# The scan stage of a recurrence: a residual copy behind the sigmoids, the exponential's table asked for early, the newer term's exponential first

## The chip, the cores and the metric

The kernel runs on one core of one Trainium2 chip. The metric is the device time of one execution in microseconds; the time of a kernel is the median of its runs. The profile is one further execution, recorded by the hardware profiler; its instructions are given in microseconds from the start of its span.

## The reference

Four sublayers follow one another on x of shape (2, 1024, 128), each as `x = x + layernorm(f(layernorm(x)))`: a block with a recurrence over time (time mix and channel mix), a gated recurrence over the batch, an attention with 16 heads, and a mixture of 8 experts of which each token takes 2. The change lies in the first, in the time mix. After a projection to k, v and r it does, channel by channel, over the 1024 steps of time:

```python
def step(carry, kv):
    aa, bb, pp = carry
    kk, vv = kv
    p = jnp.maximum(pp, u + kk)
    e1 = jnp.exp(pp - p)
    e2 = jnp.exp(u + kk - p)
    y = (e1 * aa + e2 * vv) / (e1 + e2)
    p2 = jnp.maximum(pp + w, w + kk)
    e1u = jnp.exp(pp + w - p2)
    e2u = jnp.exp(w + kk - p2)
    aa = e1u * aa + e2u * vv
    bb = e1u + e2u
    pp = p2 + jnp.log(bb)
    return ((aa, bb, pp), y)
...
x1 = x + jax.nn.sigmoid(r) * wkv
```

## The kernel before, in words

All tensors of the first sublayers stay in the on-chip memory, 128 channels on the 128 partitions, 1024 steps of time along the free dimension, one tile for each of the two batches (index `b`). Each engine has a program of its own, written out by hand in one function; the engines run in that order and wait on named semaphores. `st.sync()` lets VectorE wait until all of its own earlier instructions have written.

The recurrence is turned into scans that VectorE does in one instruction each, over 1024 steps:

- L640 scans the running maximum MM; L643 and L645 form the differences DD and their negative part EA and signal `d_ready`.
- ScalarE forms the positive part EB (L983, Relu), and then the exponentials of EA (L984, the older term's factor) and of -EB (L986, the newer term's factor), and signals `ab_exp`.
- L649 scans the denominator SS and signals `s_ready`; ScalarE takes its logarithm (L990) and signals `log_s`.
- L653 and L655 form new differences (`z_ready`); ScalarE again does Relu and two exponentials (L993, L994, L996) and signals `e_exp`.
- VectorE multiplies EB by v (L659, needs only the newer term's exponential), scans AA (L661, needs both), subtracts v (L663), and then, for each batch, L668, L670 and L673 apply the sigmoid SG (L1000) and the gate SR and signal `y_ready`.
- TensorE transposes the result (L1158), VectorE adds it to the residual XN in four chunks (L685), normalises it (L541), and TensorE transposes it again. Then the channel mix begins (L597 and L604 on VectorE, L1199 to L1216 on TensorE).

XN is written by `residual(b)`, eight activations of 128 x 128 (L962) for each batch, on ScalarE. `residual(0)` stands at the start of ScalarE's program, `residual(1)` between the first pair of exponentials and the logarithms; it signals `xn_ready1`, for which L685 waits ahead of its third chunk.

ScalarE's functions lie in tables. The compiler puts a load (ACT_TABLE_LOAD) ahead of an activation whose table is not the one loaded; a Relu or an Identity needs none of its own. The loads stand in the profile with the line of the activation behind them.

Later stages that the prediction names: the channel mix (from 82 us on), the gated recurrence, and the attention, whose long loop (L1311, L1363 and L1350 on TensorE, L1082 on ScalarE, L786 on VectorE) runs from about 204 to 570 us.

Of the kernel before, what the change touches and what calls it, by code (L numbers as in the profile page):

```python
# [6 lines left out]
ACT = mybir.ActivationFunctionType  # L7
# [7 lines left out]
P = 128  # L15
# [53 lines left out]
def sandwich_kernel(nc, x_in, wt_in, vec_in, rows_in, cos_in, sin_in, wg_in, wu_in, wd_in, wrt_in, out):  # L69
    ctx = ExitStack()  # L70
    with ctx:
        def sb(name, shape, dt=F32):
            return ctx.enter_context(nc.sbuf_tensor(name, shape, dt))
# [3 lines left out]
        def S(name):  # L77

            if name not in sems:
                sems[name] = ctx.enter_context(nc.semaphore(name))  # L80
            return sems[name]
# [8 lines left out]
        VEC = sb("VEC", [P, len(VECS)])  # L90
        ROW = sb("ROW", [P, len(ROWS) * P])
        OMV = sb("OMV", [P, 1])
        BR = CT[:, 0:len(ROWS) * P]
        BST = sb("BST", [P, len(ROWS) * P], BF16)
        R3 = sb("R3", [P, P], BF16)
# [27 lines left out]
        def blk(name):  # L123
            k = BLOCKS.index(name)
            return WT[:, k * P:(k + 1) * P]

        def vec(name):
            k = VECS.index(name)
            return VEC[:, k:k + 1]
# [9 lines left out]
        def arena(kib, n, dt=F32):  # L139
            v = ARENA[:, kib * 256:kib * 256 + n]  # L140
            return v
# [5 lines left out]
        EA = [arena(32 + 4 * b, T) for b in range(B)]  # L147
        EB = [arena(40 + 4 * b, T) for b in range(B)]
# [70 lines left out]
        PPOS = arena(77, 2 * NT * E).rearrange("p (n e) -> p n e", e=E)  # L219
        EXC = arena(78, NSP * E).rearrange("p (t e) -> p t e", e=E)  # L220
        NE, _, TEC, OFF = (ARENA[:, 80 * 256 + k * E:80 * 256 + (k + 1) * E] for k in range(4))
        NEI = ARENA[:, 80 * 256 + 4 * E:80 * 256 + 5 * E].bitcast(I32)
        small = [ARENA[:, 81 * 256 + k * NSP:81 * 256 + (k + 1) * NSP] for k in range(12)]
# [279 lines left out]
        def _(dve):  # L503
# [150 lines left out]
                st.sync()  # L654
                dve.tensor_scalar(EA[b], DD[b], 0.0, None, ALU.min).then_inc(S(f"z_ready{b}"), 1)  # L655
            for b in range(B):
                dve.wait_ge(S(f"e_exp{b}"), 1)
                dve.wait_ge(S("kvr_evacuated"), 6 * b + 5)
                st(dve.tensor_tensor(EB[b], EB[b], Vc[b], ALU.mult))  # L659
                st.sync()  # L660
                st(dve.tensor_tensor_scan(AA[b][:, 1:], EA[b], EB[b], 0.0, ALU.mult, ALU.add))  # L661
                st.sync()
                st(dve.tensor_tensor(EA[b], AA[b][:, 0:T], Vc[b], ALU.subtract))  # L663
# [40 lines left out]
            st.sync()  # L704
            st(dve.tensor_tensor(BR[:, :], ROW[:, :], BST[:, :], ALU.subtract))
            st.sync()
            for lo in (32, 64):
                st(dve.tensor_copy(BST[lo:lo + 32, :], BR[lo:lo + 32, :]))
            st.sync()
            st(dve.tensor_tensor(BR[64:96, :], BR[64:96, :], BST[64:96, :], ALU.subtract))  # L710
            st.sync()
            st(dve.tensor_copy(BST[64:96, :], BR[64:96, :]))
            dve.tensor_copy(R3[:, :], blk("rows3")).then_inc(S("biases_ready"), 1)
# [244 lines left out]
        def _(act):  # L958
            def residual(b):

                for i in range(b * TB, (b + 1) * TB):
                    ins = act.activation(XN[:, i, :], X[:, i, :], ACT.Identity, bias=NMR[:, i:i + 1],  # L962
                                         scale=RSB[:, 0, i:i + 1])
                ins.then_inc(S(f"xn_ready{b}"), 1)
# [3 lines left out]
            for c in range(NCH):  # L968
                b, q = c // QPB, c % QPB
# [5 lines left out]
            for n in range(12):  # L975
                b, q, kind = n // 6, n % 6 // 3, n % 3
                act.wait_ge(S("kvr_filled"), n + 1)
                dst = (Kc, Vc, SR)[kind][b][:, q * CH:(q + 1) * CH]
                act.activation(dst, bank[(4 + n) % 8][:, :], ACT.Sigmoid if kind == 2 else ACT.Identity)\
                   .then_inc(S("kvr_evacuated"), 1)  # L980
            for b in range(B):
                act.wait_ge(S(f"d_ready{b}"), 1)
                act.activation(EB[b], DD[b], ACT.Relu).then_inc(S("past_gaps"), 1)  # L983
                act.activation(EA[b], EA[b], ACT.Exp)  # L984
                act.wait_ge(S("past_gaps"), b + 1)
                act.activation(EB[b], EB[b], ACT.Exp, scale=-1.0).then_inc(S(f"ab_exp{b}"), 1)  # L986
            residual(1)
            for b in range(B):
                act.wait_ge(S(f"s_ready{b}"), 1)
                act.activation(Kc[b], SS[b][:, 0:T], ACT.Ln).then_inc(S(f"log_s{b}"), 1)  # L990
            for b in range(B):
                act.wait_ge(S(f"z_ready{b}"), 1)
                act.activation(EB[b], DD[b], ACT.Relu).then_inc(S("past_gaps"), 1)  # L993
                act.activation(EA[b], EA[b], ACT.Exp)  # L994
                act.wait_ge(S("past_gaps"), B + b + 1)
                act.activation(EB[b], EB[b], ACT.Exp, scale=-1.0).then_inc(S(f"e_exp{b}"), 1)  # L996
            act.mul(OMV[:, 0:1], vec("u"), -1.0).then_inc(S("minus_u"), 1)
            act.wait_ge(S("minus_u"), 1)
            for b in range(B):
                act.activation(SG[b], DD[b], ACT.Sigmoid, bias=OMV[:, 0:1]).then_inc(S(f"sig_z{b}"), 1)  # L1000
            for c in range(NCH):
                b, q = c // QPB, c % QPB
                act.wait_ge(S("xb_transposed"), c + 1)
                act.activation(XS[:, b, 1 + q * CH:1 + (q + 1) * CH], bank[4 + c][:, :], ACT.Identity,
                               bias=vec("b2"), scale=vec("g2")).then_inc(S("xb_evacuated"), 1)
# [130 lines left out]
            for s in range(NS + 1):  # L1136
# [5 lines left out]
                if s >= 1:  # L1142
# [4 lines left out]
                    if t == 0:  # L1147
                        act.wait_ge(S("slot_weights"), 1)
                    act.activation(YG[t % NX], bank[6 + t % 2][:, 0:P], ACT.Identity,  # L1149
                                   scale=SLOTW[:, t:t + 1]).then_inc(S("tile_scaled"), 1)  # L1150
# [377 lines left out]
```

## Time and profile before

| | |
|---|---|
| median of 3 runs | 763.32 us (761.14 to 765.21) |
| profiled execution | 761.76 us |
| its span, first to last instruction | 759.9 us |
| mean granted clock of TensorE | 0.869 |
| TensorE matmuls busy | 565.1 us (74%) |
| VectorE busy | 581.7 us (77%) |
| ScalarE busy | 413.4 us (54%) |
| GpSimd busy | 133.8 us (18%) |

The busy shares are means over stages that have different limits. The stage of the change lies in the first tenth of the span; the engine's instructions in order of time are given below. Where a row ends in square brackets, the engine stood idle for so long before it, and behind the arrow is what it waited for. Activations that follow one another closely overlap a little: their starts are nearer than their durations.

### The profile page before, as it was taken

Reading aid. Unit: us, or ns where it says so; the run is one execution under the profiler, and the core shown is the slowest. Engines: PE = TensorE matmul, PEld = TensorE weight load, DVE = VectorE, ACT = ScalarE, POOL = GpSimd, SP = SyncE. Lnnn points to the kernel's source line nnn. Section 1 sums busy time; section 2 is a strip of 40 time slices with the busy share of each in tenths; the row PEclk is TensorE's granted clock in tenths of the full one; section 3 lists DMA queues with packets and bytes.
Section 4 is the critical chain, followed back from the end, with each engine's and each line's share of the span. In section 5 each row is a group of like instructions: output and inputs, shape, how many; then the busy total and the mean of one; then the engine's idle time right before and its main releaser. Section 6 shows DMA issues by size and latency. Waiting matters only on the chain.

```text
span 759.9 us, 10794 instructions
## 1 busy us (share of the span) xinstructions
PE 565.1 (74%) x3479; PEld 257.3 (34%) x3479; DVE 581.7 (77%) x1228; ACT 413.4 (54%) x793; POOL 133.8 (18%) x197
## 2 busy tenths in 40 slices
PE   2502796817789999999999999999883326999840
PEld 1201574414312222222222222222323326988840
DVE  7969859478698988898988889888356585655537
ACT  3790652212407888888888888888871101433310
POOL 2000000003800000000000000000000036777740
PEclk9855898968857999999999999999996557999985
DMA  9200000001730020202001010200000001112243
GB/s 352 115 0 0 1 1 0 1 0 66 233 117 1 2 43 2 44 2 42 2 9 37 2 42 2 43 2 2 2 28 0 28 1 35 53 51 54 51 114 86
DMA packets 27288, 31.65 MB, mean 42 GB/s; under 512 B 3969, under 2 KB 23553, under 8 KB 26721
## 3 DMA queue, kind: packets, MB, share of 16 engines
q1 hardware_dynamic: 24736, 25.84, 11.4%
q0 software_dynamic: 2496, 5.12, 2.6%
q8 instruction: 29, 0.48, 0.3%
q14 instruction: 27, 0.21, 0.1%
HBM read 19.81 MB, written 10.94 MB: 40 GB/s over the span
## 4 chain that ended last, share of the span: by engine, by line
PE 51%; DVE 17%; ACT 6%; POOL 5%; issue 5%; DMA 3%; SPq 1%; ACTq 0%; POOLq 0%; DVEq 0%
PE bank L1363 17%; PE banks L1350 10%; PE bank L1311 9%; ACT ARENA L1082 4%; DVE MX L786 3%; POOL moe_out L498 3%; POOL ARENA L493 2%; PE bank L1429 2%; PE banks L1435 2%; PE bank L1446 2%; DVE TM L541 2%; DVE X L579 1%; PE bank L1320 1%; ACT XS L1107 1%; DVE ARENA L885 1%
## 5 line engine op out<-in xcount | busy, mean ns | idle before, releaser
L786 DVE TENSOR_REDUCE MX<-banks 128x1 f32<-128x1024 f32 x256 | 300.6, 1216 | 37.0 <-PE banks L1350 34.4
L1082 ACT ACTIVATE ARENA<-bank 128x512 f32<-128x512 f32 x512 | 268.6, 602 | 52.4 <-PE bank L1311 51.4
L1311 PE MATMUL bank<-ARENA,KS 51*128 51x512 bf16 x512 | 173.0, 386 | 7.8 <-ACT ARENA L1082 6.9
L1350 PE MATMUL banks<-KS,ARENA 48*128 48x512 bf16 x512 | 151.0, 403 | 5.6 <-DVE MX L786 4.5
L1363 PE MATMUL bank<-ARENA 128*9 128x512 f32 x1024 | 134.7, 598 | 10.9 <-ACT XS L1107 10.2
L1350 PEld LDWEIGHTS banks<-KS,ARENA 48*128 48x128 bf16 x512 | 31.7, 95 | 147.7 <-DVE MX L786 127.4
L1311 PEld LDWEIGHTS bank<-ARENA,KS 51*128 51x128 bf16 x512 | 46.0, 94 | 79.2 <-ACT ARENA L1082 58.5
L462 POOL TENSOR_TENSOR XN<-XS,RDEN 128x128 f32<-128x128 f32 x16 | 6.5, 406 | 300.0 <-PE bank L1311 263.7
L1141 ACT ACTIVATE ARENA<-bank 128x384 f32<-128x384 f32 x39 | 19.2, 491 | 46.3 <-PE bank L1429 46.3
L493 POOL DMA_INDIRECT ARENA<-moe_in,GIX x39 | 39.6, 1014 | 22.5 <-DVE GIX L913 10.9
L498 POOL DMA_INDIRECT moe_out<-ARENA,SIX x39 | 38.8, 996 | 14.6 <-issue 10.7
L1149 ACT ACTIVATE ARENA<-bank,ARENA 128x128 f32<-128x128 f32 x39 | 14.3, 368 | 48.9 <-PE bank L1446 48.9
L935 DVE COPY ARENA<-bank 128x128 f32<-128x128 f32 x39 | 11.4, 292 | 37.7 <-PE bank L1420 37.7
L1446 PE MATMUL bank<-WD,ARENA 128*128 x234 | 34.4, 283 | 4.7 <-issue 4.4
L1158 PE MATMUL bank<-WT,TM 128*128 128x128 f32 x40 | 9.7, 412 | 33.7 <-DVE TM L541 27.7
L1429 PE MATMUL bank<-ARENA 128*128 128x128 f32 x234 | 34.1, 284 | 0.8 <-DVE ARENA L935 0.8
L1435 PE MATMUL banks<-ARENA 128*128 128x128 f32 x234 | 33.6, 281 | 0.0
L1446 PEld LDWEIGHTS bank<-WD,ARENA 128*128 128x128 f32 x234 | 29.1, 191 | 8.6 <-issue 8.5
L1158 PE MATMUL banks<-WT,TM 128*128 128x128 f32 x40 | 8.8, 374 | 30.6 <-DVE TM L541 30.6
L1429 PEld LDWEIGHTS bank<-ARENA 128*128 128x128 f32 x234 | 30.5, 199 | 1.5 <-DVE ARENA L935 1.5
L1435 PEld LDWEIGHTS banks<-ARENA 128*128 128x128 f32 x234 | 30.5, 199 | 0.0
L1363 PEld LDWEIGHTS bank<-ARENA 128*9 128x9 f32 x1024 | 15.6, 88 | 43.0 <-issue 26.5
(266 smaller groups left out, 716.1 us busy)
## 6 DMA issues: line engine op xcount, KB each, us to landing
KS<-k_stacks SPq DMA_DIRECT2D x16, 192.0 KB, 3.4
ARENA<-q_stacks SPq DMA_DIRECT2D x32, 96.0 KB, 3.6
k_stacks<-ARENA SPq DMA_DIRECT2D x8, 256.0 KB, 2.9
ARENA<-moe_out SPq DMA_DIRECT2D x8, 256.0 KB, 5.1
WD<-in_wd SPq DMA_DIRECT2D x1, 1536.0 KB, 18.7
q_stacks<-ARENA SPq DMA_DIRECT2D x4, 384.0 KB, 3.0
WG<-in_wg SPq DMA_DIRECT2D x1, 1408.0 KB, 13.4
WU<-in_wu SPq DMA_DIRECT2D x1, 1408.0 KB, 16.3
```

Source lines behind the costliest of these rows:

```text
L493: pool.indirect_dma_start(XG[s % NX], None, XD, bass.IndirectOffsetOnAxis(GIX[:, s:s + 1], 0))\
L498: pool.indirect_dma_start(YD, bass.IndirectOffsetOnAxis(SIX[:, t:t + 1], 0), YG[t % NX], None)\
L786: dve.tensor_reduce(MX[:, rnd % 2, side, m:m + 1], PS[pair % 2], AXX, ALU.max, negate=True)\
L1082: ins = act.activation(PT[u % NPT], o[:, :], ACT.Exp, scale=SCALE)
L1141: act.activation(SL[s % 2], bank[s % 2][:, 0:FIP], ACT.Silu).then_inc(S("silu_done"), 1)
L1158: ins = pe.transpose(dst[:, j * P:(j + 1) * P], src(c * TPC + j), ident)
L1311: ins = pe.matmul(o[:, :], KS[row:row + MROW + 3, g % 2, slot, kt * P:(kt + 1) * P], QS[row:row + MROW + 3, g % 2, rnd % QPB, slot, :], st ...
L1350: ins = pe.matmul(PS[pair % 2][:, kk * CH:(kk + 1) * CH], QS[rows, g % 2, half, slot, t * P:(t + 1) * P], KS[rows, g % 2, slot, kk * CH:(k ...
L1363: ins = pe.matmul(bank[7][32 * j:32 * j + VW, :], VS[:, g // NG * TB + kt, g % NG * HG + j, :], PT[(HG * k + j) % NPT], start=kt == 0, sto ...
L1429: ins = pe.matmul(bank[s % 2][:, js], EG[s % 2][:, js], XC[s % 2], start=True, stop=True)
L1435: ins = pe.matmul(bank[2 + s % 2][:, js], EU[s % 2][:, js], XC[s % 2], start=True, stop=True)
L1446: ins = pe.matmul(bank[6 + t % 2][:, 0:P], HT[t % 2][:, j * P:(j + 1) * P], WD[:, :, :, :].rearrange("p e j c -> p (e j c)")[:, bass.ds(e ...
```

## The change

Four things are done on ScalarE, one on VectorE.

- `residual(1)` is moved from ahead of the logarithms to behind the sigmoids.
- A helper `load_exp` is added: an exponential of one element for each partition, into a new tile IDLE that nobody reads. It is called ahead of the first pair of exponentials and again behind the logarithms.
- In the second pair, the newer term's exponential (of EB) comes ahead of the older term's (of EA).
- Instead of one signal `e_exp` behind both there are two, `new_exp` and `old_exp`.
- VectorE waits for `new_exp` ahead of L659 and for `old_exp` ahead of L661.

```diff
+        IDLE = sb("IDLE", [P, 1])
...
             for b in range(B):
-                dve.wait_ge(S(f"e_exp{b}"), 1)
+                dve.wait_ge(S(f"new_exp{b}"), 1)
                 dve.wait_ge(S("kvr_evacuated"), 6 * b + 5)
                 st(dve.tensor_tensor(EB[b], EB[b], Vc[b], ALU.mult))
+                dve.wait_ge(S(f"old_exp{b}"), 1)
                 st.sync()
                 st(dve.tensor_tensor_scan(AA[b][:, 1:], EA[b], EB[b], 0.0, ALU.mult, ALU.add))
...
+            def load_exp():
+
+                act.activation(IDLE[:, 0:1], vec("u"), ACT.Exp, scale=0.0)
+
+            load_exp()
             for b in range(B):
                 act.wait_ge(S(f"d_ready{b}"), 1)
                 act.activation(EB[b], DD[b], ACT.Relu).then_inc(S("past_gaps"), 1)
                 act.activation(EA[b], EA[b], ACT.Exp)
                 act.wait_ge(S("past_gaps"), b + 1)
                 act.activation(EB[b], EB[b], ACT.Exp, scale=-1.0).then_inc(S(f"ab_exp{b}"), 1)
-            residual(1)
             for b in range(B):
                 act.wait_ge(S(f"s_ready{b}"), 1)
                 act.activation(Kc[b], SS[b][:, 0:T], ACT.Ln).then_inc(S(f"log_s{b}"), 1)
+            load_exp()
             for b in range(B):
                 act.wait_ge(S(f"z_ready{b}"), 1)
                 act.activation(EB[b], DD[b], ACT.Relu).then_inc(S("past_gaps"), 1)
-                act.activation(EA[b], EA[b], ACT.Exp)
                 act.wait_ge(S("past_gaps"), B + b + 1)
-                act.activation(EB[b], EB[b], ACT.Exp, scale=-1.0).then_inc(S(f"e_exp{b}"), 1)
+                act.activation(EB[b], EB[b], ACT.Exp, scale=-1.0).then_inc(S(f"new_exp{b}"), 1)
+                act.activation(EA[b], EA[b], ACT.Exp).then_inc(S(f"old_exp{b}"), 1)
             act.mul(OMV[:, 0:1], vec("u"), -1.0).then_inc(S("minus_u"), 1)
             act.wait_ge(S("minus_u"), 1)
             for b in range(B):
                 act.activation(SG[b], DD[b], ACT.Sigmoid, bias=OMV[:, 0:1]).then_inc(S(f"sig_z{b}"), 1)
+            residual(1)
```

## Rows read from the trace of the kernel before

**Rows 1.** Stretches: length, busy of PE, PEld, DVE, ACT, POOL, PEclk, DMA share, GB/s.

```profile
27.60:51.00 23.40, 2.46 (x10) 1.12 (x8) 16.67 (x14) 19.70 (x26) 0.00 (x0) 0.58 0.00 0
51.00:81.80 30.80, 6.90 (x28) 5.28 (x28) 29.69 (x77) 7.92 (x9) 0.00 (x0) 0.50 0.00 0
...
204.00:237.00 33.00, 29.13 (x80) 4.61 (x80) 30.70 (x27) 9.36 (x17) 5.78 (x9) 0.53 0.33 102
```

**Rows 2.** The chain that ended last, its first piece: start, length, what.

```profile
83.92 0.04 issue
```

**Rows 3.** ScalarE in order of time: start, us (of a merged row from first to last), instruction.

```profile
31.91 1.06 ACT L983 ACTIVATE ARENA<-ARENA 128x1024 f32<-128x1024 f32 x1 [2.01 <-DVE ARENA L645]
32.99 1.28 ACT L984 ACT_TABLE_LOAD   x1
...
36.19 1.04 ACT L983 ACTIVATE ARENA<-ARENA 128x1024 f32<-128x1024 f32 x1
...
38.08 1.04 ACT L986 ACTIVATE ARENA<-ARENA 128x1024 f32<-128x1024 f32 x1
39.03 3.17 ACT L962 ACTIVATE XN<-X,NMR,RSB 128x128 f32<-128x128 f32 x8
42.22 1.28 ACT L990 ACT_TABLE_LOAD   x1
43.51 2.00 ACT L990 ACTIVATE ARENA<-ARENA 128x1024 f32<-128x1024 f32 x2
46.59 1.06 ACT L993 ACTIVATE ARENA<-ARENA 128x1024 f32<-128x1024 f32 x1 [1.07 <-DVE ARENA L655]
47.66 1.28 ACT L994 ACT_TABLE_LOAD   x1
...
49.92 1.04 ACT L996 ACTIVATE ARENA<-ARENA 128x1024 f32<-128x1024 f32 x1
...
53.70 0.19 ACT L997 ACTIVATE OMV<-VEC 128x1 f32<-128x1 f32 x1
...
55.20 2.19 ACT L1000 ACTIVATE ARENA<-ARENA,OMV 128x1024 f32<-128x1024 f32 x2
```

**Rows 4.** VectorE in order of time, the same columns.

```profile
36.32 2.29 DVE L649 TENSOR_TENSOR_SCAN ARENA<-ARENA 128x1024 f32<-128x1024 f32 x1 [0.25 <-ACT ARENA L986]
39.16 2.29 DVE L649 TENSOR_TENSOR_SCAN ARENA<-ARENA 128x1024 f32<-128x1024 f32 x1 [0.54 <-ACT ARENA L986]
44.60 1.23 DVE L653 TENSOR_TENSOR ARENA<-ARENA 128x1024 f32<-128x1024 f32 x1 [3.15 <-ACT ARENA L990]
...
50.99 1.23 DVE L659 TENSOR_TENSOR ARENA<-ARENA 128x1024 f32<-128x1024 f32 x1 [2.57 <-ACT ARENA L996]
52.25 2.29 DVE L661 TENSOR_TENSOR_SCAN ARENA<-ARENA 128x1024 f32<-128x1024 f32 x1
...
55.72 1.22 DVE L659 TENSOR_TENSOR ARENA<-ARENA 128x1024 f32<-128x1024 f32 x1
...
61.88 1.22 DVE L670 TENSOR_TENSOR ARENA<-ARENA 128x1024 f32<-128x1024 f32 x1
63.21 1.23 DVE L673 TENSOR_TENSOR ARENA<-ARENA 128x1024 f32<-128x1024 f32 x1
...
69.44 1.47 DVE L685 TENSOR_TENSOR XN<-XN,banks 128x512 f32<-128x512 f32 x2
```

**Rows 5.** ScalarE in the channel mix: a Relu and the Square that reads it.

```profile
85.12 0.60 ACT L1012 ACTIVATE ARENA<-bank 128x512 f32<-128x512 f32 x1 [1.42 <-PE bank L1199]
85.75 0.63 ACT L1016 ACTIVATE ARENA<-ARENA 128x512 f32<-128x512 f32 x1
```

**Rows 6.** TensorE in the attention's loop, in order of time: groups of eight L1363.

```profile
233.09 1.89 PE L1363 MATMUL bank<-ARENA 128*9 128x512 f32 x8
...
236.53 1.04 PE L1363 MATMUL bank<-ARENA 128*9 128x512 f32 x8
...
239.15 1.05 PE L1363 MATMUL bank<-ARENA 128*9 128x512 f32 x8
```

## Prediction, made blind

> **What bounds the kernel now.** The change touches one short stage, the recurrence of the first attention block, so I read the profile in four steps. First the busy time by stretch [rows 1]. In the first stretch, 27.60 to 51.00 us, neither VectorE (16.67 us busy of 23.40) nor ScalarE (19.70 us) is full: they hand work to one another and each stands while the other works. In the next stretch, 51.00 to 81.80 us, VectorE is busy 29.69 of 30.80 us, and what it does there is a fixed sequence. Second the chain that ended last [rows 2]: it is followed back only to 83.92 us, the first matmul of the channel mix, so for the time ahead of that I follow the engines. Third and fourth the instructions of ScalarE and of VectorE in order of time [rows 3, 4]. VectorE waits for ScalarE twice for long: 3.15 us ahead of L653 (for the logarithm L990) and 2.57 us ahead of L659 (for the exponential L996). From L659 at 50.99 us on it doesn't wait again until the channel mix. So the number to find is when L659 of the first batch can start, and what is added behind it.
>
> **The scans (first early request of the table).** ScalarE stands idle for 2.01 us ahead of L983 at 31.91 [rows 3], so the new load (1.28 us) and the one-element exponential (priced as L997, also one element by 128: 0.19 us) take about 1.50 us of an idle stretch that begins at 29.90. They cost nothing; without that cover they would cost 1.5 us of ScalarE. The load at 32.99 disappears. The gain is small, because VectorE is the later one here: it comes free at 36.07 (36.32 less 0.25 idle) [rows 4], and before that the second batch's differences aren't ready either. ScalarE's Relu of the second batch can then start at 36.10 rather than 36.19, and its two exponentials and the scan L649 follow at the same spacing. I take 0.07 us: last exponential ended at 39.05 (was 38.08 + 1.04 = 39.12), second scan ended at 41.38 (was 41.45).
>
> **The logarithms (the residual moved).** Now eight activations of L962 stand ahead of the logarithm, 39.03 to 42.20, then a load at 42.22, then L990 at 43.51, though the first scan had ended at 38.61 [rows 3, 4]. Without them the load runs 39.07 to 40.35 and the first logarithm 40.36 to 41.42 (1.06 after a gap). VectorE started L653 at 44.60, 0.03 us behind the end of L990 (43.51 + 1.06); with the same hand-over it starts at 41.46: **3.14 us earlier**. VectorE itself is free at 41.38, so ScalarE is still the later of the two. The second logarithm waits for the second scan, 41.41 to 42.46.
>
> **The second pair of exponentials.** Before, L659 followed L653 by 50.99 - 44.60 = 6.39 us: differences, Relu (L993 at 46.59, which is 1.99 us after L653), load at 47.66, exponential of EA, exponential of EB from 49.92 to 50.96. Now the load follows the second logarithm at once: 42.48 to 43.76, and the small exponential 43.77 to 43.96. The first Relu would be ready at 41.46 + 1.99 = 43.45, so it is held until 43.87 (activations back to back start 0.09 to 0.10 us before the one ahead has ended), and ends at 44.91. The newer term's exponential stands directly behind the Relu that it reads. A self-wait like this is seen in the channel mix, where L1016 starts 0.03 us behind the end of L1012 [rows 5]; so 44.94 to 46.00, and L659 at 46.03. That is 4.57 us behind L653 instead of 6.39: **1.82 us**. Of this 0.95 is the exchanged order (one exponential fewer in front). The early request gives 0.87: without it the Relu would run 43.45 to 44.51, the load to 45.81, the exponential to 46.88. EA's exponential, 45.91 to 46.95, ends before VectorE's multiplication does at 47.26, so the scan doesn't wait for it.
>
> At this place two rules of the Trainium skill speak. The trace has a load in front of L994, behind a logarithm [rows 3]. The page "ScalarE: Activation LUTs", section "Table sets: the hidden batching unit", says that one set holds both the logarithm and the exponential, so that going from one to the other needs no second load; by that the early request behind the logarithms would buy none of the 0.87 us, and the sum would be 3.9 us instead of 4.8. The same page, section "What ACT_TABLE_LOAD costs", has 1283 ns for the load, as here, but a drain of 1380 ns beside it; the trace shows none (L990 starts 0.01 us behind the load, and the load 0.02 us behind L962).
>
> **What is added.** VectorE has one wait more ahead of the scan L661, for the older term. Where it already passes two waits, the gap is wider: L673 starts at 63.21, 0.11 us after L670 ended (61.88 + 1.22), while L661 with one wait starts 0.03 after L659 [rows 4]. So 0.07 to 0.08 us for each batch, **0.15 us** back. From below it could be 0, from above a wait that is truly open; ScalarE has 0.3 us to spare for the first batch. For the second batch the new exponentials run 46.86 to 49.94, and L659 needs them at 55.72 - 4.9 = 50.8: 1.8 us to spare for the newer, more for the older.
>
> **What is moved.** The residual's eight activations (3.17 us) now follow the sigmoids. Counting on from 49.94: L997, load, two sigmoids (2.19), so about 53.5 [rows 3]; VectorE wants the first sigmoid only behind its second L663, about 55.7. The residual ends near 56.7; its first reader is the third L685, which goes from the row at 69.44 to 64.6 [rows 4]. Cover of 8 us, and ScalarE has nothing else there. Were the cover gone, it would cost up to 3.17 us. These instructions issue no DMA, and SP's and POOL's queues are not passed. Number of loads: one less at L984 and L994 each, one more at each request.
>
> **Sum.** 3.14 + 1.82 - 0.15 = 4.81 us at L673, and everything up to the channel mix follows VectorE without a gap, so it is kept. Profiled execution: 761.76 - 4.81 = 756.95, with a span of 755.1 (759.9 before). The median of the runs shown is 763.32, 1.56 above that execution, so **758.5 us**, 0.63% less. The three runs shown spread over 4.1 us; 0.5% (3.8 us) is about what a measurement of this kernel can tell from no change, so the gain stands only 1 us beyond it.
>
> **Rivals.**
> 1. The early request buys nothing: the exponential is in the set already loaded, or the load goes elsewhere. Only 3.94 us are left: 759.4. Against it: a load stands before L994 today, directly behind its Relu, that is, at the place of its first user. Chance 0.07.
> 2. Changing the table is dearer once it stands right behind work than where it had an idle stretch. It would be paid twice on the path, for the logarithm and for the exponential. I price it by the only duration that the rows have: a load that takes twice its 1.28 us at both places leaves 4.81 - 2.56 = 2.25 us: 761.1. (With the drain that the Trainium skill gives in "ScalarE: Activation LUTs", section "What ACT_TABLE_LOAD costs", it would be 4.81 - 2.76 = 2.05 us.) Against it, [rows 3] has a load directly behind L962 with 0.02 us. Chance 0.03.
> 3. The gain doesn't reach the end: a later stage waits for something that isn't earlier. Then 763.3. For it: the chain can't be read ahead of 83.92. Against it: VectorE's work has no gap from 50.99 on, and the long loads of weights are over by then (no bytes move in the stretch from 27.60 to 81.80 [rows 1]). Chance 0.06.
> 4. Slower: TensorE's granted clock. In the stretch from 204 to 237 us it is at half (1.2 GHz, granted clock 0.53 as a mean), though TensorE is busy [rows 1]. Around 236 it rises, and the groups of eight L1363 go from 3.44 us apart (233.09 to 236.53) to 2.62, at 2.4 GHz [rows 6]. When it rises need not move with the work. Each microsecond spent at half clock in that loop loses 0.24 us (1 - 2.62/3.44), so the gain is gone after 20 us more at half clock, and the kernel is slower by over 0.5% after 36 us more. Chance 0.06, 0.04 of it past that point. The same mechanism in small, a rise a few microseconds sooner or later at any of the stages, is in the range: it works both ways.
>
> **How the numbers follow.** The forecast has 0.78, the rivals 0.07, 0.03, 0.06 and 0.06. With an error of some 1.3 us on a median (a third of the runs' spread), the forecast gives "faster by over 0.5%" (below 759.5) in 78 of 100, rival 1 in half of its cases: 0.61 + 0.03 = 0.64. Slower by over 0.5%: 0.04 and 0.01 for chance, 0.05. The rest, 0.31, within 0.5%. The range for 8 in 10: downward 2.3 us for the clock and the spread, 756.2; upward to rival 2, 761.2.
>
> **What the new profile would show.** A load near 29.9 and none between L983 and L984; the residual behind the sigmoids, near 53.5; a load directly behind the first stage's last exponential near 39.1; L653 at 41.5; Relu behind a one-element exponential near 43.9; L659 at 46.0; the scan 0.1 us behind L659; the first L1199 at 79.1 instead of 83.96. If L659 is at 46.9, the request bought nothing; if L653 is past 42.5, loads are dearer; if all this is right and the time isn't, the gain went later, and the stage to look at is that of 204 to 237 us. The prediction is wrong if VectorE shows idle time after L659, or if the loop after 237 us starts less than 4 us earlier.

## The result and the profile after

The changed kernel has a median of 758.12 us (six runs, 756.23 to 759.89) against 763.39 us (six runs of the kernel before on the same chip, 761.14 to 765.21). The ratio is 0.9932, with a 95% interval of 0.9909 to 0.9955: 5.3 us less, where 4.81 were forecast (758.5). In a second comparison it was 757.38 against 761.89 us, ratio 0.9941 (0.9920 to 0.9962), 4.5 us. The profiled execution took 759.18 us with a span of 757.4, which is 2.6 us under the one profiled before, not 5; the last part of this section says where the difference lies.

All line numbers move by one to eight: L640 is now L641, L653 L654, L659 L660, L661 L663, L962 L964, L996 L1002, L1199 L1207, L1363 L1371.

ScalarE after, in order of time (start, us, instruction), which answers to [rows 3]:

```profile
29.88 1.28 ACT L985 ACT_TABLE_LOAD   x1
31.18 0.20 ACT L985 ACTIVATE IDLE<-VEC 128x1 f32<-128x1 f32 x1
31.89 1.06 ACT L990 ACTIVATE ARENA<-ARENA 128x1024 f32<-128x1024 f32 x1 [0.51 <-DVE ARENA L646]
...
36.07 1.06 ACT L990 ACTIVATE ARENA<-ARENA 128x1024 f32<-128x1024 f32 x1 [1.24 <-DVE ARENA L646]
...
39.04 1.28 ACT L996 ACT_TABLE_LOAD   x1
40.33 2.10 ACT L996 ACTIVATE ARENA<-ARENA 128x1024 f32<-128x1024 f32 x2
42.46 1.28 ACT L985 ACT_TABLE_LOAD   x1
43.75 0.20 ACT L985 ACTIVATE IDLE<-VEC 128x1 f32<-128x1 f32 x1
43.86 1.04 ACT L1000 ACTIVATE ARENA<-ARENA 128x1024 f32<-128x1024 f32 x1
44.93 1.06 ACT L1002 ACTIVATE ARENA<-ARENA 128x1024 f32<-128x1024 f32 x1
...
50.02 1.28 ACT L1007 ACT_TABLE_LOAD   x1
51.32 2.19 ACT L1007 ACTIVATE ARENA<-ARENA,OMV 128x1024 f32<-128x1024 f32 x2
53.41 3.17 ACT L964 ACTIVATE XN<-X,NMR,RSB 128x128 f32<-128x128 f32 x8
```

The reader is to see that every load now stands where the engine had nothing else to do or directly behind the last user of the table before: at 29.88 in the idle stretch, at 39.04 behind the last exponential (the residual used to stand there), at 42.46 behind the second logarithm. The fourth load, for the sigmoids, stands where it stood. The residual comes last, at 53.41.

VectorE after, the same columns, which answers to [rows 4]:

```profile
35.95 2.29 DVE L650 TENSOR_TENSOR_SCAN ARENA<-ARENA 128x1024 f32<-128x1024 f32 x1
39.05 2.29 DVE L650 TENSOR_TENSOR_SCAN ARENA<-ARENA 128x1024 f32<-128x1024 f32 x1 [0.81 <-ACT ARENA L993]
41.42 1.23 DVE L654 TENSOR_TENSOR ARENA<-ARENA 128x1024 f32<-128x1024 f32 x1
...
46.02 1.23 DVE L660 TENSOR_TENSOR ARENA<-ARENA 128x1024 f32<-128x1024 f32 x1 [0.78 <-ACT ARENA L1002]
47.35 2.29 DVE L663 TENSOR_TENSOR_SCAN ARENA<-ARENA 128x1024 f32<-128x1024 f32 x1
...
64.61 1.47 DVE L687 TENSOR_TENSOR XN<-XN,banks 128x512 f32<-128x512 f32 x2
```

The wait of 3.15 us ahead of the new differences is gone (L654 at 41.42 instead of 44.60), that of 2.57 us ahead of the multiplication is 0.78 (46.02 instead of 50.99), and the third chunk of the residual is taken at 64.61 instead of 69.44. VectorE's busy time between the first multiplication and the channel mix is that of before, with 1.2 us idle in 31 (second row below; columns as in [rows 1]):

```profile
27.60:46.02 18.42, 2.43 (x10) 1.13 (x8) 16.54 (x13) 16.04 (x19) 0.00 (x0) 0.69 0.00 0
46.02:76.95 30.93, 6.87 (x28) 5.29 (x28) 29.68 (x77) 12.04 (x18) 0.00 (x0) 0.50 0.00 0
```

So the channel mix starts at 79.14 instead of 83.96 [rows 2]: 4.82 us earlier, forecast 4.81. From there on executions differ. TensorE after, in this execution, in order of time:

```profile
79.14 3.50 PE L1207 MATMUL bank<-ARENA,WT 128*128 128x512 f32 x4 [0.93 <-DVE ARENA L605]
82.48 1.88 PE L1207 MATMUL banks<-ARENA,WT 128*128 128x512 f32 x4
```

and the same kernel in the second comparison:

```profile
78.94 1.98 PE L1207 MATMUL bank<-ARENA,WT 128*128 128x512 f32 x4 [1.17 <-DVE ARENA L605]
80.76 1.88 PE L1207 MATMUL banks<-ARENA,WT 128*128 128x512 f32 x4
```

The first four matmuls take 3.50 us in the one and 1.98 in the other. In the first the granted clock is at half (0.50) up to 82 us, in the second it rose in the transposes before 78 us (0.65 in the stretch 76 to 78, 1.00 from 78 on). Before, the rise fell between 82 and 83 us, just ahead of this stage. That is 1.5 us, and it isn't the only such place. The start of the first instruction of each stage in the profiled executions (the last column: the start of the last addition, L572):

| kernel | channel mix | maxima (L786) | attention's output (L1391) | experts (L1429) | last addition |
|---|---|---|---|---|---|
| before | 84.0 | 202.0 | 570.2 | 633.0 | 755.1 |
| changed | 79.1 | 199.8 | 568.6 | 632.6 | 752.5 |
| changed, again | 78.9 | 198.4 | 567.3 | 628.5 | 750.1 |

From the maxima to the attention's output it is 368.2, 368.9 and 368.9 us. Between the channel mix and the maxima it is 118.0, 120.6 and 119.4; from the attention's output to the experts 62.9, 63.9 and 61.2; there too the granted clock differs (from 572 to 576 us it is 0.50 in the first of the two changed executions and 1.00 in the second). From the experts to the last addition it is 122.0, 119.9 and 121.6. One profile alone would have said 2.6 us, another 5.0.

### The profile page after: what moved, and what is told of

Same layout as the page of the kernel before. It is cut to its first block, busy times and chain, and to the rows that moved or that the text cites. A ratio compares the mean times of both kernels' runs of the same rounds, so it can differ in the third digit from the quotient of the medians.

```text
span 757.4 us, 10798 instructions
## 1 busy us (share of the span) xinstructions
PE 567.7 (75%) x3479; PEld 257.2 (34%) x3479; DVE 582.5 (77%) x1228; ACT 414.0 (55%) x795; POOL 133.6 (18%) x197
## 4 chain that ended last, share of the span: by engine, by line
PE 52%; DVE 17%; ACT 6%; POOL 6%; issue 5%; DMA 3%; SPq 1%; ACTq 0%; POOLq 0%; DVEq 0%
PE bank L1371 17%; PE banks L1358 10%; PE bank L1319 9%; ACT ARENA L1090 4%; DVE MX L788 3%; POOL moe_out L499 3%; POOL ARENA L494 3%; PE bank L1437 2%; DVE TM L542 2%; PE banks L1443 1%; PE bank L1454 1%; PE bank L1328 1%; DVE X L580 1%; ACT XS L1115 1%; DVE ARENA L887 1%
## 5 line engine op out<-in xcount | busy, mean ns | idle before, releaser
L1371 PE MATMUL bank<-ARENA 128*9 128x512 f32 x1024 | 135.3, 601 | 10.9 <-ACT XS L1115 10.2
L1371 PEld LDWEIGHTS bank<-ARENA 128*9 128x9 f32 x1024 | 15.7, 89 | 43.1 <-issue 27.0
```

The source lines that it names most:

```text
L1371: ins = pe.matmul(bank[7][32 * j:32 * j + VW, :], VS[:, g // NG * TB + kt, g % NG * HG + j, :], PT[(HG * k + j) % NPT], start=kt == 0, sto ...
```

## The experiments

Each kernel is compared with the kernel before on the same chip. In the text below, "at the channel mix" is the start of the first matmul of L1199 (before: 83.96), which is what the stage of the change can be read by with an error of 0.1 to 0.2 us; the time of the whole has a spread of some 4 us within each kernel. Part of that error is that the recurrence itself starts at slightly different times: its first scan, L640 (L641), is at 27.61 before and at 27.58 in the changed kernel, 27.36 in its second profile, and between 27.48 and 27.55 in the four experiments that follow. Where hundredths matter, times are counted from there.

**The residual put back** (`residual_back`), all else as changed:

```diff
+            residual(1)
             for b in range(B):
                 act.wait_ge(S(f"s_ready{b}"), 1)
...
                 act.activation(SG[b], DD[b], ACT.Sigmoid, bias=OMV[:, 0:1]).then_inc(S(f"sig_z{b}"), 1)
-            residual(1)
```

> The changed kernel with the second residual back ahead of the logarithms; both early requests, the exchanged order and the two signals stay. If the sum of hand-overs holds, the logarithm starts again near 43.5 us, L654 at 44.6, and L660 4.6 us behind it, at 49.2: 1.7 us less than the kernel before (761.7, ratio 0.998), first matmul of the channel mix at 82.2. If the gain came from the early requests and not from the moved residual, the time stays at 758 (0.993). If the moved residual is worth less than its 3.17 us because the logarithm's load waits for something else, L654 comes earlier than 44.6.

Measured: 758.96 against 762.42 us, ratio 0.9949 (0.9924 to 0.9973). ScalarE and then VectorE, in order of time:

```profile
38.83 3.17 ACT L964 ACTIVATE XN<-X,NMR,RSB 128x128 f32<-128x128 f32 x8
42.02 1.28 ACT L997 ACT_TABLE_LOAD   x1
43.31 2.00 ACT L997 ACTIVATE ARENA<-ARENA 128x1024 f32<-128x1024 f32 x2
...
44.40 1.23 DVE L654 TENSOR_TENSOR ARENA<-ARENA 128x1024 f32<-128x1024 f32 x1 [3.15 <-ACT ARENA L997]
48.90 1.23 DVE L660 TENSOR_TENSOR ARENA<-ARENA 128x1024 f32<-128x1024 f32 x1 [0.68 <-ACT ARENA L1003]
```

The wait of 3.15 us is back to the hundredth, and L660 follows L654 by 4.50 us (expected 4.6). The channel mix starts at 82.02, 1.9 us earlier than before and 2.9 later than the changed kernel: the moved residual is worth some 3 us of the 4.8. The whole is 3.5 us under the kernel before, more than the 1.7 expected, and the ratio expected (0.998) lies just outside the interval; the time of the whole alone could not have told this from the rival that the residual is worth nothing (0.993). More on that below.

**Without the early requests** (`no_request`): both calls of `load_exp` are taken out.

```diff
-            load_exp()
...
-            load_exp()
```

> The changed kernel without the two early one-element exponentials. By the sum: L654 still at 41.5, but the load stands between the Relu and the newer term's exponential, so L660 goes from 46.0 to 46.9, and the time is 0.9 us more than the changed kernel, 3.9 less than before (759.5, ratio 0.995). If the early request buys nothing, L660 stays at 46.0. The first request should be worth under 0.1 us, since VectorE is the later one at the first scan.

Measured: 758.06 us, ratio 0.9943 (0.9920 to 0.9965).

```profile
43.44 1.06 ACT L998 ACTIVATE ARENA<-ARENA 128x1024 f32<-128x1024 f32 x1 [0.97 <-DVE ARENA L656]
44.51 1.28 ACT L1000 ACT_TABLE_LOAD   x1
45.81 1.06 ACT L1000 ACTIVATE ARENA<-ARENA 128x1024 f32<-128x1024 f32 x1
...
46.90 1.23 DVE L660 TENSOR_TENSOR ARENA<-ARENA 128x1024 f32<-128x1024 f32 x1 [1.63 <-ACT ARENA L1000]
```

The load stands between the Relu and its exponential again, and L660 is at 46.90 rather than 46.02; the channel mix starts at 80.02, 0.9 us later than in the changed kernel. L654 is at 41.45 against 41.42. Counted from the first scan of the recurrence (27.53 here, 27.58 there), the second L650 starts after 11.55 us here, as in the kernel before (39.16 less 27.61) and in `residual_only`, and after 11.47 or 11.48 in the changed kernel, `residual_back` and `old_order`, which have the early load: the first request is worth 0.07 to 0.08 us. The distance from L654 to L660 is 5.45 us against 4.60: the second request is worth 0.85. The first rival is out.

**The old order of the two exponentials** (`old_order`):

```diff
+                act.activation(EA[b], EA[b], ACT.Exp).then_inc(S(f"old_exp{b}"), 1)
                 act.wait_ge(S("past_gaps"), B + b + 1)
                 act.activation(EB[b], EB[b], ACT.Exp, scale=-1.0).then_inc(S(f"new_exp{b}"), 1)
-                act.activation(EA[b], EA[b], ACT.Exp).then_inc(S(f"old_exp{b}"), 1)
```

> The changed kernel with the older term's exponential first again, each with its own signal. By the sum L660 goes from 46.0 to 46.8 (an exponential of 0.95 us in front, less the 0.12 us of the self-wait that it hides), and the time is 0.8 us more than the changed kernel (ratio to before 0.995). A rival: the scan, not the multiplication, sets the pace, since it needs both terms; then the order is worth nothing and L663 stays at 47.35.

Measured: 758.47 us, ratio 0.9939 (0.9916 to 0.9962). VectorE:

```profile
46.77 1.22 DVE L660 TENSOR_TENSOR ARENA<-ARENA 128x1024 f32<-128x1024 f32 x1 [1.58 <-ACT ARENA L1003]
48.10 2.29 DVE L663 TENSOR_TENSOR_SCAN ARENA<-ARENA 128x1024 f32<-128x1024 f32 x1
```

L660 is 0.75 us later than in the changed kernel and the scan with it (48.10 against 47.35); the channel mix starts at 79.89. Behind L654, which is at 41.38 here, L660 comes after 5.39 us instead of 4.60, so the order is worth 0.79. The multiplication sets the pace, as forecast.

**The residual alone** (`residual_only`): the kernel before, with `residual(1)` behind the sigmoids and nothing else changed.

> The kernel before with only the residual moved behind the sigmoids. By the sum L653 starts at 41.5 rather than 44.6 and L659 6.4 us behind it, at 47.9: 3.1 us less than before (760.2, ratio 0.996). If this part is the whole of the change, 758.1 (0.993); if residual copies late hold VectorE in the third L685, less than 3.1 and idle time ahead of L685.

Measured: 757.19 us, ratio 0.9923 (0.9897 to 0.9949).

```profile
41.47 1.23 DVE L653 TENSOR_TENSOR ARENA<-ARENA 128x1024 f32<-128x1024 f32 x1
...
47.86 1.23 DVE L659 TENSOR_TENSOR ARENA<-ARENA 128x1024 f32<-128x1024 f32 x1 [2.57 <-ACT ARENA L995]
49.12 2.29 DVE L661 TENSOR_TENSOR_SCAN ARENA<-ARENA 128x1024 f32<-128x1024 f32 x1
```

The stage does what the sum says to 0.03 us: L653 at 41.47, L659 at 47.86 with its 2.57 us of waiting, the channel mix at 80.84, 3.1 us earlier than before. L659 follows L653 by 6.39 us, in `no_request` L660 follows L654 by 5.45, and between these two only the order of the exponentials differs, and with it the wait for the older one: without the early load the order is worth 0.94 us. But the whole is 5.2 us under the kernel before, and 3.1 (0.9959) is outside the interval. By its median alone this run would bear out the rival that the residual is all of the change (0.993); the stage shows that it isn't.

For these four kernels, compared with the same runs of before, the stage gives 1.9, 3.9, 4.1 and 3.1 us, the medians 3.5, 4.4, 4.0 and 5.2. The order of the medians isn't that of the stage. The medians rest on six to eight runs each that spread over 3 to 4.5 us. In the profiled execution of `residual_only` it is 61.3 us from L1391 to L1429, against 62.9 before and 63.1 for two of its neighbours: a place at which executions of one kernel also differ (63.9 and 61.2 in the two of the changed kernel).

The surplus goes with TensorE's clock. The mean granted clock over the executions is 0.870 before, 0.873 with the residual put back, 0.871 without the requests, 0.872 in the old order and 0.876 with the residual alone. Within one kernel, too, the executions with the higher clock are the shorter ones: over all 130 executions on record in these comparisons, each taken from the mean of its kernel, 0.4 us less for each 0.001. Carried to 0.870 with that, the means lie 2.2, 3.9, 3.6 and 2.9 us under the kernel before, near the stage's 1.9, 3.9, 4.1 and 3.1. This is an estimate from a correlation, good to about 1 us, since less of a stage at half clock raises the mean by itself. Why the clock was granted higher in the kernel with the residual alone stays open.

**The changed kernel again, and with eight more additions on VectorE** (`after_again`, `delay8`):

```diff
+            for _ in range(8):
+                st.sync()
+                st(dve.tensor_tensor(MM[0][:, 1:], Vc[0], Vc[1], ALU.add))
             dve.wait_ge(S("uc0_ready"), 1)
```

> The changed kernel as it is, on the chip of the following runs: again 4.8 us under the kernel before, ratio 0.9937; the first matmul of the channel mix at 79.1 in its profile. Where the clock of TensorE rises in that stage is left to the run: the first four L1207 take 2.0 us after the rise and 3.5 us ahead of it.

> The changed kernel with eight more additions of VectorE (128 x 1024, 1.22 us and a self-wait of 0.04 us each) behind the last product of the scan stage, 10.1 us together; nothing is computed otherwise. If the stage is passed on one to one to the end (the forecast's step), the time is 10.1 us above the changed kernel: 768.2, ratio to before 1.007. If something later holds the end (third rival), less; if a later stage runs in step with a clock that doesn't move with the work, the difference is off by one or two microseconds either way.

Measured: 757.38 us (ratio 0.9941, 0.9920 to 0.9962) and 766.79 us (1.0063, 1.0041 to 1.0084). The row of the additions:

```profile
63.26 10.05 DVE L680 TENSOR_TENSOR ARENA<-ARENA 128x1024 f32<-128x1024 f32 x8
```

The additions take 10.05 us, the channel mix starts at 88.8 instead of 78.9, 9.9 us later, and the whole is 9.4 us longer. Against the kernel before, the channel mix is 4.9 us later and the whole 4.9 us longer. A stage that comes later by so much is passed on nearly one to one, and nothing later holds the end: the third rival is out for shifts of this size.

**Ten constant matmuls in TensorE's idle time** (`warm10`), between the two rounds of transposes:

```diff
                     transposes(lambda i: EB[b][:, (i - b * TB) * P:(i - b * TB + 1) * P], QPB * b + q,
                                bank[QPB * b + q], "y_transposed")
+            for _ in range(10):
+                pe.matmul(bank[7][:, :], blk("wr"), WT[:, 0:CH], start=True, stop=True)
```

> The changed kernel with ten more matmuls of TensorE (128 x 512, float32, constants, into a bank that is overwritten later) in its idle time between the two rounds of transposes of this stage, about 65 to 73 us. If the clock rises in that work, the transposes and the first matmuls of the channel mix run at the full clock: L1207's first four in 2.0 rather than 3.5 us, and L1224 begins at about 87.7 rather than 89.4; up to 1.7 us less than an execution with the late rise, and nothing less than one with the early rise, so 0.5 to 1 us on the median. If the rise comes no earlier, the same time; if the matmuls hold the transposes up, more.

Measured: 756.59 us, ratio 0.9936 (0.9914 to 0.9958), 0.8 us under the changed kernel of the same comparison, from which it can't be told. Busy times and clock by stretch (columns as in [rows 1]):

```profile
64.00:68.00 4.00, 4.00 (x10) 2.29 (x9) 3.86 (x14) 0.00 (x0) 0.00 (x0) 0.50 0.00 0
68.00:72.00 4.00, 4.00 (x10) 1.71 (x9) 3.67 (x30) 0.00 (x0) 0.00 (x0) 0.99 0.00 0
```

The clock is at full from about 68 us, and stays so into the channel mix. The matmuls end at 75.27, though, and the transposes that could begin near 73.8 begin at 75.10; at full clock they catch up, and the first L1209 is at 78.94 with 1.98 us for four, as in the lucky execution above. In this profile the first maximum comes at 195.7, 2.7 us ahead of the changed kernel's second one, and as much is lost again from L1391 to L1429 (63.9 against 61.2).

**One wait ahead of the scan** (`one_wait`, one run):

```diff
-                st(dve.tensor_tensor(EB[b], EB[b], Vc[b], ALU.mult))
-                dve.wait_ge(S(f"old_exp{b}"), 1)
-                st.sync()
+                dve.tensor_tensor(EB[b], EB[b], Vc[b], ALU.mult).then_inc(S(f"scan_in{b}"), 1)
+                dve.wait_ge(S(f"scan_in{b}"), 2)
```

with ScalarE's older exponential counting up `scan_in` as well.

> The changed kernel with one semaphore for both of the things that the scan L663 waits for (the multiplication and the older term's exponential both count it up), so that VectorE passes one wait ahead of the scan rather than two. By the price of 0.07 to 0.08 us for a wait already open, the scan starts 0.03 us behind the multiplication rather than 0.10, and L687 0.15 us earlier. If the gap of 0.10 us is that of the scan itself, it stays.

```profile
45.99 1.22 DVE L660 TENSOR_TENSOR ARENA<-ARENA 128x1024 f32<-128x1024 f32 x1 [0.78 <-ACT ARENA L1001]
47.25 2.29 DVE L662 TENSOR_TENSOR_SCAN ARENA<-ARENA 128x1024 f32<-128x1024 f32 x1
```

The scan follows after 0.04 us instead of 0.10 (47.35 in the changed kernel): 0.06 us is the price of the wait that was already open. The third chunk of the residual starts at 64.45 against 64.61, of which 0.03 is the start of the recurrence. The one time, 760.29 us, says nothing about 0.16 us.

**Both together, and the same idea ahead of the attention's loop** (`warm_one`, `warm_loop`, `warm_all`). The addition for the loop:

```diff
                 if kk == 1:
                     ins.then_inc(S("maximum_filled"), 1)
+                if kk == 1 and 16 <= n < AHEAD - 2:
+                    if n == 17:
+                        pe.wait_ge(S("v_ready"), NCH)
+                    pe.matmul(bank[7][:, 0:3 * P], IDB[:, :], BST[:, :], start=True, stop=True)
```

> The changed kernel with both of the small gains together: one semaphore ahead of the scan (0.17 us, both batches) and the ten constant matmuls between the transposes. In the profile L1209's first four take 2.0 us and the matmuls of L1226 begin 5.2 us before those of the kernel before. In time 0.5 to 1 us under the changed kernel: 757.5 against a before of 763 (ratio 0.992 to 0.993). If the late rise of the clock is given back later in any case, the same as the changed kernel.

> The changed kernel with a constant matmul (bf16, 384 columns) behind every second matmul of the maxima in the stretch of about 207 to 226 us, ahead of the attention's loop, where TensorE works at half its clock. If the clock rises in that stretch for it, the loop begins at the full clock: from the first L1319 on, groups of L1363's kind 2.6 us rather than 3.4 us apart, 2 to 3 us less (755.5, ratio 0.990). If it doesn't rise, TensorE has 1.17 us of work for each 1.17 us of VectorE's, and the time is the same or up to 2 us more.

> All three together: one semaphore, the matmuls between the transposes and those ahead of the loop. If all of them hold: 3 to 4 us under the changed kernel, 754.5 (ratio 0.989). If the loop's start doesn't profit: as the first kernel of this call.

Measured against 762.62 us: `warm_one` 756.39 (0.9919, 0.9894 to 0.9944), `warm_loop` 760.59 (0.9972, 0.9954 to 0.9990), `warm_all` 758.94 (0.9948, 0.9931 to 0.9965). `warm_loop` in a stretch ahead of the loop (columns as in [rows 1]), and two of its VectorE rows:

```profile
211.00:235.00 24.00, 24.00 (x63) 4.31 (x61) 21.21 (x18) 5.34 (x9) 0.83 (x4) 0.50 0.15 33
```

```profile
210.37 1.23 DVE L788 TENSOR_REDUCE MX<-banks 128x1 f32<-128x1024 f32 x1 [0.17 <-PE banks L1358]
211.77 1.23 DVE L788 TENSOR_REDUCE MX<-banks 128x1 f32<-128x1024 f32 x1 [0.17 <-PE banks L1358]
```

TensorE is shown busy for all of 24 us (21.89 in the changed kernel) and its clock stays at half. The additional matmul only makes VectorE wait: the maxima are now 1.40 us apart instead of 1.17 (17.58 us for 15 in the chain of the kernel before), and the first matmul of L1363's kind comes at 234.1 instead of 230.9. So of the two cases expected for `warm_loop` it is the one without a rise; it lies 2.0 us under the kernel before, where the changed kernel lay 4.5 and 5.3 under it. `warm_all` has the same late start (231.8, with the first maximum at 197.4) and misses what was expected: it is not 3 to 4 us under the changed kernel, nor the same as `warm_one`, but some 2.5 us over the latter. In the profile of `warm_one` the first four matmuls take 1.99 us, and its L1225 begins at 87.74, 5.0 us before L1216 of the kernel before (5.2 expected) and no earlier than L1224 in the changed kernel's second profile (87.69). `warm_one` has the lowest median of all, 6.2 us under the kernel before, but its 1.0 us under the changed kernel (of another comparison) is less than these runs can tell.

## Why the prediction held

- *What bounds the stage.* Right: VectorE's start of L659 was the number to find. The two waits named went from 3.15 and 2.57 us to none and 0.78, and everything behind moved with them.
- *The first request and the scans.* Forecast: nothing, and 0.07 us at the second scan, which would end at 41.38. Measured: it starts at 39.05 and ends at 41.34, 0.11 us earlier than before, of which 0.03 is the earlier start of the recurrence; so 0.08, and without the request these 0.08 us are gone.
- *The logarithms.* Forecast 3.14 us, L653 at 41.46. Measured 41.42, and 41.47 with the residual alone. The experiment that puts it back loses 2.9 to 3.0 us.
- *The second exponentials.* Forecast 1.82 us, L659 4.57 us behind L653. Measured 4.60 (41.42 to 46.02), so 1.79. The parts: request 0.87, measured 0.85 (5.45 against 4.60 us behind L654); order 0.95, measured 0.94 where the request is missing. With the request in place the order is worth 0.79, because the newer exponential then has to wait for the Relu directly ahead of it (0.03 us behind its end, 44.93 against 44.90, instead of overlapping it by 0.09): the parts depend on the order in which they are counted, their sum doesn't.
- *The added wait.* Forecast 0.15 us for both batches. Measured 0.06 to 0.07 for each; from the first multiplication to the channel mix's first VectorE instruction it is 30.93 us (46.02 to 76.95) against 30.79 before (50.99 to 81.78), 0.14 more.
- *The moved residual is covered.* Forecast to start near 53.5 and to end near 56.7. Measured 53.41 to 56.58; its reader starts at 64.61.
- *The sum.* Forecast 4.81 us at the end of the stage. Measured 4.82 at the channel mix, and 5.3 and 4.5 in the two comparisons of the whole. That the first median came within 0.4 us of 758.5 is in part luck: the interval of that comparison reaches from 3.4 to 6.9 us, and with the residual alone the median was 2 us from what its stage gave.
- *The table rules.* By the rule of the Trainium skill, "ScalarE: Activation LUTs", section "Table sets: the hidden batching unit", no load would be needed between logarithm and exponential. The trace has one (L985 at 42.46), so the request had something to bring forward. Loads stay at 1.28 us right behind work, and nothing like a drain stands beside them (the load at 42.46 starts 0.03 us behind the logarithm's end, its exponential at 43.75 is 0.01 us behind the load's, and the logarithm at 40.33 is 0.01 behind the load's end at 40.32), so the second rival is out as well.
- *The step that missed.* I wrote that the forecast would be wrong if the loop after 237 us started less than 4 us earlier, and that a lost gain would be found in the stretch from 204 to 237 us. In the profiled execution the first L1363 came 2.2 us earlier (230.9 against 233.1), in the second one 3.6 (229.5), and yet the medians moved by 5.3 and 4.5. That stretch took no part: from the first maximum to the first L1363 it is 31.1 us in both, and within 0.1 us of that in all profiles but those with matmuls added ahead of the loop. The difference arose ahead of it: 1.5 us at the channel mix (the later rise of the clock), 0.2 behind it, and another 0.9 between the first projection of the attention (178.6 before, 175.5 after) and the first maximum (202.0 and 199.8), the start of which now runs at half clock (rows below). The clock was named as what could shift the result: as a rival at one place, where it didn't vary, and at all others only as part of the range, where it did. And the sign of being wrong was made to hang on one execution's later stages, which scatter by 2 us.

The first four matmuls of the attention's first projection, before:

```profile
178.60 1.88 PE L1278 MATMUL bank<-CT,WT 128*128 128x512 f32 x4
```

and after:

```profile
175.49 3.04 PE L1286 MATMUL bank<-CT,WT 128*128 128x512 f32 x4
```

## What to carry to other kernels

Where two engines hand work to one another, look at what stands in the queue between a signal and its user: a copy that nobody needs for 30 us, a table load, a term that is needed one instruction later. Each of the three was worth its own duration less what another wait had covered of it (3.0 to 3.1 of 3.17 us, 0.85 of 1.28, 0.8 to 0.9 of 0.95), and the sum of such terms held to 0.1 us at the end of the stage. Read a gain of this size there, and take the whole from medians, with care: single profiled executions of one kernel differed by 2.4 us, and medians of six to eight runs lay up to 2 us from what the stage gave.

## What the runs showed of the hardware

- In the kernel with matmuls added ahead of the loop TensorE is shown busy 24.00 of 24.00 us at a granted clock of 0.50, while with ten float32 matmuls between the transposes the clock was 0.50 from 64 to 68 us and 0.99 from 68 to 72. Why the clock rises in the one and not in the other stays open.
- A wait on a semaphore that is already open was not free on VectorE here: two waits ahead of an instruction left a gap of 0.10 us (L660 to L663 in the changed kernel), one left 0.03 to 0.04 (before, and `one_wait`).
- Whether the clock rises just ahead of the channel mix or 3 us into it differs between executions of one kernel (first four matmuls 1.98 or 3.50 us; 3.78 in the kernel with the residual put back), and it is 1.5 of the 1.7 us by which the two profiles of the changed kernel differ at the start of L1224 (89.42 and 87.69).
